# The last batch's MLP in the written order of a kernel's ending: fifteen net stages in front of it instead of eight

## The chip, the core and the metric

The kernel runs on one core of a Trainium2 chip. A core has TensorE (PE; its weight loads are shown apart as PEld), VectorE (DVE), ScalarE (ACT), GpSimd (POOL) and SyncE (SP, which here issues the loads and stores). Each engine runs its own list of instructions in order and waits for the others through semaphores. The metric is the time on the device in microseconds (us), the median of several runs. The kernel before takes 1707.11 us (three runs, 1706.67 to 1707.14).

## What is computed

An activation x of four batches (256 rows of 128 numbers each) goes through a decoder of six layers (self attention with a mask, cross attention to a context, an MLP), and then through three small attention networks, one after the other. These three are what the change moves:

```
x = decoder(ctx, x)                     # 6 layers, 16 heads of 64
# net 1 and net 3
Q, K, V = x@Wq + bq, ctx@Wk + bk, ctx@Wv + bv
x = x + (softmax(Q@K.T * scale) @ V) @ Wo + bo
# net 2
w = softmax(Q@K.T * scale, axis=1)      # over the rows of x
x = layernorm(w @ V + x) * gamma + beta
```

The batches never meet. In each batch the nets need the result of the decoder's last MLP, and each net needs the one before it.

## The kernel before, in words

In a layer the kernel walks 64 steps, one for each pair of heads: 32 of self attention and 32 of cross attention, eight for each batch. A step holds the scores of one pair, the transposes (*turn*) and values products of earlier ones, and beside them one piece of other work (a *filler*: a projection, a normalisation's transpose, half of an MLP's up product, an MLP's down product). Every engine has a function that walks the same steps and issues its own part.

The last layer's walk ends at its step 62. What is left then is written out by hand in the tuple `ENDING` (lines 85 to 92), and all four computing engines run through it in the order written. It has two kinds of entries. The named ones are the remains of the decoder:

- *heads 63*: exponentials of the last head of pair 63; *turn 62* and *turn 63*: transposes of the probabilities of these pairs; *values 60* and *values 62*: values products of two pairs each; *output 60* and *output 62*: their output projections. The last of them completes the cross attention of batch 3.
- *fill up 2* and *fill down 2*: second half of the up product, and the down product, of the MLP of batch 2.
- *bias 3*, *sum 3*, *normal 3*, *norm 3*: bias, residual sum and moments, normalisation, and transpose of the rows of batch 3 in front of its MLP; *up 3 0*, *up 3 1*, *down 3*: its MLP.

The others are bare digits. A digit is a batch, and the n-th time that it stands in the tuple it means the n-th of that batch's 18 net stages: rows, query, scores, turn, values, out for the first and third net; rows, query, scores, turn, out, gain for the second. `stages()` (line 211) makes the list from it, and `nth()` counts from the same list which value of a semaphore a stage has to wait for. So the tuple sets the order on each engine and the counts of the waits, and nothing else.

A net stage is spread over engines by the four functions `stage`. *rows*: TensorE transposes x (L685), ScalarE copies (L864), GpSimd adds the bias (L1364) or, in the second net, VectorE adds one to the values (L1071). *query*: product (L690), ScalarE copies with bias (L867). *scores*: product (L699), VectorE shifts and takes the row minimum (L1075), ScalarE takes exponentials (L873). *turn*: VectorE inverts the sums (L1082) and scales (L1085), and in the first and third net TensorE transposes (L706) and ScalarE copies (L878). *values*: product (L712) and copy (L882). *out*: product (L727) and VectorE's addition to x (L1093); in the second net the product with the values (L720), the addition, moments (L1099 to L1106), and on GpSimd root and normalisation (L1369, L1373). *gain*: VectorE (L1112, L1116).

The PSUM banks of the nets are fixed for each batch and come out of the decoder's own. Batch 0's first stage waits for the down product of batch 0 and older exponentials, batch 1's for the exponentials of heads 63, batch 2's for both copies of turn 63, and batch 3's for its own down product. *fill up 2* goes into the half of the bank that *turn 63* or *turn 62* uses; its wait follows from where it stands (`AT[task] < AT["turn 63"]`). The output of each batch is stored by SP when its third net is done.

In the tuple before, eight digits stand in front of *down 3*: batch 0's rows, query, scores and turn, batch 1's rows, query and scores, and batch 2's rows.

Of the kernel before, what the change touches and what calls it, by code (L numbers as in the profile page):

```python
# [56 lines left out]
def next_layers(kind, b, c):  # L57
# [25 lines left out]
WARM_NORMS = {STEPS + 2: 2, STEPS + 5: 3}  # L83

ENDING = (
# [6 lines left out]
)  # L92
AT = {task: STEPS + i for i, task in enumerate(ENDING) if not task.isdigit()}
LATE = {"fill up 2": ("mlp_up", 2, 1), "fill down 2": ("mlp_down", 2, 0), "norm 3": ("norm_mlp", 3, 0),
# [1395 lines left out]
```

## Time and profile before

| | |
|---|---|
| median of three runs | 1707.11 us |
| the profiled execution, its own time | 1706.3 us |
| its span in the profile | 1704.5 us |
| mean granted clock of TensorE | 0.993 |
| TensorE busy | 1640.0 us, 96% |
| VectorE busy | 1360.4 us, 80% |
| ScalarE busy | 1311.7 us, 77% |
| GpSimd busy | 1000.0 us, 59% |

The span is the profiled execution from its first to its last instruction; the rows are from that one execution. Busy time of TensorE counts pipelined matmuls whose ends are modelled. A row of the timeline gives start, length, engine, line, operation and tiles, and in brackets how long the engine was idle before it and who ended that. A row of the chain of waits is one link of the chain that ended last. The ending starts at about 1618.5 us; the last addition is at 1700.7, and the four stores follow.

### The profile page before, as it was taken

The numbers are of one execution on the slowest core, as the hardware profiler recorded it, in microseconds if no ns is written. First come the engines' busy times: TensorE is split into PE (matmuls) and PEld (weight loads), VectorE is DVE, ScalarE is ACT, GpSimd is POOL, SyncE is SP. The second block draws the span as 40 slices with busy tenths as digits, with TensorE's granted clock in tenths as the row PEclk, the third lists the DMA queues.
The fourth block names the chain that finished last, engine by engine and source line by source line (L and its number), as shares of the span: only waits on it lengthen the run. The fifth ranks groups of instructions, "written<-read, shape, count | busy, mean of one in ns | idle before, by whom it ended". The sixth has DMA issues, their size and how long they took to land. (4 is left out here: it accounts for less than half of the span.)

```text
span 1704.5 us, 51509 instructions
## 1 busy us (share of the span) xinstructions
PE 1640.0 (96%) x18680; PEld 1328.0 (78%) x18680; DVE 1360.4 (80%) x5447; ACT 1311.7 (77%) x4347; POOL 1000.0 (59%) x2083
## 2 busy tenths in 40 slices
PE   5999999999999999999999999999999999999976
PEld 4788787788777887777888777888778788877765
DVE  6988878888877888787888878888887888867735
ACT  5778887878887777887777888777887777877843
POOL 4556765556775556666555766555676555555522
PEclk9999999999999999999999999999999999999998
DMA  7100200100200010100010020010020000000000
GB/s 185 46 1 2 53 2 2 54 2 2 53 2 2 9 48 2 38 17 2 2 54 2 2 53 2 2 54 2 2 53 2 2 17 2 2 2 2 2 1 13
DMA packets 53770, 33.93 MB, mean 20 GB/s; under 512 B 21649, under 2 KB 50193, under 8 KB 53521
## 3 DMA queue, kind: packets, MB, share of 16 engines
q1 hardware_dynamic: 53520, 30.64, 6.7%
q8 instruction: 153, 2.51, 0.6%
q14 instruction: 97, 0.79, 0.1%
HBM read 30.11 MB, written 0.52 MB: 18 GB/s over the span
## 5 line engine op out<-in xcount | busy, mean ns | idle before, releaser
L1293 POOL TENSOR_SCALAR probs<-probs,row_inv 128x256 f32<-128x256 f32 x1536 | 708.7, 479 | 567.5 <-DVE row_inv L988 566.2
L813 ACT ACTIVATE probs<-scores,min_u 128x256 f32<-128x256 f32 x1536 | 711.9, 478 | 167.1 <-DVE min_u L978 166.5
L813 ACT ACTIVATION_READ_ACCUMULATOR probs<-scores,min_u 128x1 f32 x1536 | 323.3, 210 | 0.0
L978 DVE CUSTOM_DVE_ANT_0 scores<-scores,neg_self 128x256 f32<-128x256 f32 x768 | 302.1, 454 | 23.2 <-PE scores L508 17.7
L978 DVE CUSTOM_DVE_ANT_0 scores<-scores,neg_cross 128x256 f32<-128x256 f32 x768 | 302.1, 454 | 13.4 <-PE scores L508 10.3
L549 PEld LDWEIGHTS turned<-ident,probs 64*128 64x128 f32 x6144 | 225.0, 139 | 110.0 <-issue 84.8
L832 ACT ACTIVATE q_hi<-q_ps 128x512 fp32r<-128x512 f32 (+1 forms) x382 | 187.4, 490 | 126.9 <-PE q_ps L533 125.6
L549 PE MATMUL turned<-ident,probs 64*128 64x64 f32 x6144 | 274.9, 229 | 9.6 <-DVE v L1021 3.1
L993 DVE COPY probsT<-turned 128x512 f32<-128x512 f32 x384 | 261.6, 681 | 13.0 <-PE turned L549 12.3
L821 ACT ACTIVATE probsT<-turned 128x512 f32<-128x512 f32 x384 | 237.1, 617 | 27.3 <-PE turned L549 25.3
L999 DVE TENSOR_TENSOR q_lo<-q_ps,q_hi 128x512 fp32r<-128x512 f32 (+1 forms) x382 | 210.3, 551 | 56.6 <-ACT q_hi L832 55.4
L988 DVE RECIPROCAL row_inv<-row_sum 128x2 f32<-128x2 f32 x768 | 116.8, 158 | 152.2 <-ACT probs L813 143.7
L978 DVE DVE_READ_ACCUMULATOR2_ANT min_u<- 128x1 f32 x1536 | 214.3, 140 | 0.0
L570 PE MATMUL att<-probsT,src 128*64 128x256 f32 x1536 | 187.0, 385 | 0.0
L570 PE MATMUL att<-probsT,v 128*64 128x256 f32 x1536 | 187.0, 385 | 0.0
L570 PEld LDWEIGHTS att<-probsT,v 128*64 128x64 f32 x1536 | 101.9, 136 | 61.7 <-issue 14.1
L570 PEld LDWEIGHTS att<-probsT,src 128*64 128x64 f32 x1536 | 101.9, 136 | 58.0 <-issue 7.5
L508 PE MATMUL scores<-src_hi,q_hi 64*128 64x256 f32 x768 | 129.5, 321 | 9.9 <-ACT probs L813 8.3
L508 PE MATMUL scores<-q_hi 64*128 64x256 f32 x768 | 129.4, 322 | 9.2 <-ACT probs L813 8.6
L533 PE MATMUL q_ps<-tn_hi,qk_hi 128*128 128x256 f32 x380 | 127.3, 335 | 5.9 <-DVE tn_lo L1253 3.7
L826 ACT ACTIVATE attT<-att 128x512 f32<-128x512 f32 x192 | 118.7, 618 | 5.2 <-PE att L570 3.9
L508 PE MATMUL scores<-src_hi,q_lo 64*128 64x256 f32 x768 | 114.1, 278 | 0.0
(216 smaller groups left out, 3270.2 us busy)
## 6 DMA issues: line engine op xcount, KB each, us to landing
w_qkv<-in_sa_kv SPq DMA_DIRECT2D x12, 512.0 KB, 6.4
w_qkv<-in_sa_q SPq DMA_DIRECT2D x6, 512.0 KB, 4.9
w_o<-in_sa_ow SPq DMA_DIRECT2D x6, 512.0 KB, 4.0
cw<-in_ca_qT SPq DMA_DIRECT2D x6, 512.0 KB, 6.4
cw<-in_ca_ow SPq DMA_DIRECT2D x6, 512.0 KB, 7.0
cw<-in_ca_kvT SPq DMA_DIRECT2D x24, 128.0 KB, 4.5
w_up<-in_ff_w SPq DMA_DIRECT2D x6, 256.0 KB, 2.9
w_down<-in_ff_w SPq DMA_DIRECT2D x6, 256.0 KB, 3.2
```

The source lines that it names most:

```text
L508: mm = nc.tensor.matmul(scores[:, score_bank(s, j), r, :], q[half, s % 4, 0, rows_at], keys, start=(i == 0), stop=(i == 2))
L533: mm = nc.tensor.matmul(bank[:, j, :], w, tn[:, b, :], start=(i == 0), stop=(i == 2))
L549: mm = nc.tensor.transpose(turned_half(h)[:, j, k, r, :], probs[half, 2 * (s % 2) + j, r, k * P:(k + 1) * P], ident[half, half])
L570: mm = nc.tensor.matmul(att[j * D:(j + 1) * D, pair_of_two(s)], val, probsT[:, slot + j, k, :], start=(k == 0), stop=(k == RT - 1))
L813: e = nc.scalar.activation(probs[:, slot, r, :], scores[:, score_bank(s, j), r, :], ACT.Exp, bias=min_u[:, slot, r:r + 1], scale=-1.0, acc ...
L821: nc.scalar.activation(probsT_half(seg.pair(s), 1), whole_half(1), ACT.Copy).then_inc(turned_taken[1], 1)
L826: nc.scalar.activation(flat(attT[:, :, :]), att[:, :], ACT.Copy).then_inc(att_taken, 1)
L832: nc.scalar.activation(q_hi[:, s % 4, 0:n, :], bank[:, 0:n, :], ACT.Copy).then_inc(q_hi_taken, 1)
L978: d = nc.vector.tensor_tensor_reduce(out=scores[:, score_bank(s, j), r, :], in0=scores[:, score_bank(s, j), r, :], in1=neg_cross[:, b, :] ...
L993: nc.vector.tensor_copy(probsT_half(seg.pair(s), 0), whole_half(0)).then_inc(turned_taken[0], 1)
L999: nc.vector.tensor_tensor(q_lo[:, s % 4, 0:n, :], bank[:, 0:n, :], q_hi[:, s % 4, 0:n, :].bitcast(F32), ALU.subtract).then_inc(q_taken, 1)
L1293: g = nc.gpsimd.tensor_scalar(probs[:, slot, r, :], probs[:, slot, r, :], row_inv[:, slot, r:r + 1], 1.0, ALU.mult, ALU.mult)
```

## The change

Only `ENDING` changes. All its entries are the same, in another order. Fifteen digits now stand in front of *down 3*: batch 0's rows to values, batch 1's rows to out (its whole first net), and batch 2's rows to turn. *heads 63* stands first, *fill up 2* behind *turn 63* instead of in front of it, and the last eight entries are the same but for two outputs that change places.

```diff
 ENDING = (
-          "0", "turn 62", "heads 63", "values 60", "fill up 2", "turn 63", "output 60", "bias 3", "values 62",
-          "fill down 2", "1", "output 62", "0", "2", "sum 3", "normal 3", "norm 3", "0", "1", "up 3 0", "0", "up 3 1",
-          "1", "down 3", "3", "2", "1", "3", "0", "3", "2", "0", "1", "3", "2", "3", "3", "1", "0", "3", "1", "3",
-          "1", "3", "2", "3", "3", "0", "1", "0", "2", "2", "0", "3", "2", "0", "1", "3", "3", "3", "1", "2", "0",
-          "0", "3", "2", "2", "3", "0", "0", "3", "1", "2", "1", "1", "2", "2", "0", "2", "1", "0", "2", "1", "2",
-          "1", "0", "2", "1",
+          "heads 63", "turn 62", "values 60", "0", "turn 63", "1", "0", "fill up 2", "1", "output 60", "values 62",
+          "bias 3", "1", "fill down 2", "output 62", "1", "sum 3", "2", "0", "1", "normal 3", "2", "norm 3", "1", "2",
+          "up 3 0", "0", "up 3 1", "2", "0", "down 3", "0", "3", "2", "0", "3", "2", "0", "3", "0", "3", "3", "2",
+          "1", "0", "3", "1", "2", "3", "0", "3", "1", "3", "2", "1", "3", "3", "1", "0", "2", "3", "2", "1", "3",
+          "0", "3", "0", "3", "0", "3", "2", "2", "1", "3", "2", "1", "0", "2", "1", "3", "0", "2", "1", "2", "1",
+          "2", "0", "1",
 )
```

## Rows read from the trace of the kernel before

**Rows 1.** The page, first part: busy time of each engine.

```profile
PE 1640.0 (96%) x18680; PEld 1328.0 (78%) x18680; DVE 1360.4 (80%) x5447; ACT 1311.7 (77%) x4347; POOL 1000.0 (59%) x2083
```

**Rows 2.** Windows: stretch, its length, PE, PEld, DVE, ACT, POOL busy, clock, DMA.

```profile
1618.50:1643.00 24.50, 19.51 (x156) 15.55 (x155) 7.42 (x29) 11.58 (x33) 8.73 (x19) 0.93 0.00 1
1643.00:1657.50 14.50, 12.34 (x65) 9.26 (x66) 6.69 (x27) 8.23 (x22) 0.87 (x2) 1.00 0.01 2
1657.50:1676.50 19.00, 12.26 (x58) 9.42 (x57) 12.88 (x58) 7.24 (x26) 6.84 (x10) 0.91 0.00 0
1676.50:1701.20 24.70, 19.09 (x80) 14.76 (x80) 11.59 (x46) 9.85 (x28) 5.92 (x11) 0.79 0.00 1
```

**Rows 3.** Timeline of TensorE from the ending's start to batch 3's first net.

```profile
1623.36 0.71 PE L549 MATMUL turned<-ident,probs 64*128 64x64 f32 x16 [1.02 <-ACT upT L848]
...
1629.97 0.60 PE L690 MATMUL scores<-cw,e_wq 128*128 128x256 f32 x2
...
1633.32 0.66 PE L605 MATMUL att<-ident,z 128*128 128x128 f32 x2 [2.53 <-DVE z L1050]
...
1640.95 2.02 PE L643 MATMUL att<-w_down,upT 128*128 128x128 f32 x16 [0.15 <-ACT upT L848]
1643.49 0.44 PE L685 MATMUL out_ps<-ident,x 128*128 128x128 f32 x2 [0.52 <-DVE x L1062]
```

**Rows 4.** Chain of waits, in order of time: start, length, engine, tile, line.

```profile
1650.83 0.66 PE turned L706 x4
1651.49 0.92 PE att L712 x4
...
1652.96 0.71 PE out_ps L727 x4
...
1655.84 0.48 ACT cw L867
...
1656.37 1.15 PE att L699 x4
...
1657.53 0.43 DVE att L1075
...
1658.44 1.03 ACT w_qkv L873 x4
...
1659.69 0.63 DVE w_qkv L1085 x2
...
1660.37 2.06 PE out_ps L720 x8
...
1669.68 0.39 ACT cw L864
...
1670.12 0.71 PE out_ps L690 x2
...
1673.44 0.44 DVE x L1093
...
1674.87 0.33 DVE turned L1075
```

**Rows 5.** Windows of one microsecond, columns as in rows 2.

```profile
1661.00:1662.00 1.00, 1.00 (x6) 1.00 (x6) 0.00 (x0) 0.00 (x0) 0.00 (x0) 0.50 0.00 0
1691.00:1692.00 1.00, 1.00 (x4) 0.82 (x3) 0.00 (x0) 0.15 (x1) 0.00 (x0) 0.50 0.00 0
```

**Rows 6.** Timeline of ScalarE, one copy of turned probabilities.

```profile
1697.57 0.60 ACT L878 ACTIVATE cw<-scores 128x512 f32<-128x512 f32 x1 [0.63 <-PE scores L706]
```

**Rows 7.** Timeline of GpSimd, one normalisation of the second net.

```profile
1664.78 1.57 POOL L1373 TENSOR_SCALAR z<-x,mean_var,rstd 128x128 f32<-128x128 f32 x2
```

**Rows 8.** Timeline of TensorE: batch 3's last product, scores at half clock, the end.

```profile
1683.66 0.61 PE L727 MATMUL out_ps<-e_wo,w_qkv 128*128 128x128 f32 x4
...
1690.31 1.99 PE L699 MATMUL turned<-e_kT,cw 128*128 128x256 f32 x4
...
1700.08 0.61 PE L727 MATMUL scores<-e_wo,w_qkv 128*128 128x128 f32 x4
```

## Prediction

> **What bounds the kernel now.** I read the page first: TensorE is busy for 96% of the span [rows 1], so in the six layers little can be had by order. The change touches only the order of the ending, so I cut the span there into four stretches [rows 2]. From 1618.5 us to the last addition no engine is full: the PE column gives 19.51 of 24.50, 12.34 of 14.50, 12.26 of 19.00 and 19.09 of 24.70 us, and VectorE is above TensorE in one stretch only (12.88 of 19.00). The ending is thus bound by hand-overs between engines, each of which runs the written list strictly in its order. The timeline shows two such waits: batch 3's normalisation transpose starts at 1633.32 after 2.53 us without a matmul, and its rows for the first net start at 1643.49, as soon as its MLP sum is there [rows 3]. The chain of waits then goes down one net stage after the other [rows 4]. The clock column is the last thing to read: it is 0.93, 1.00, 0.91 and 0.79 of full in the four stretches [rows 2], that is 2.4 GHz with episodes of 1.2 GHz (0.50 [rows 5]) behind the emptier places.
>
> **What one stage costs.** From [rows 4], start to start: copy of the rows to query 0.44; query matmuls to their copy 0.73 at full clock (0.71 and a hand-over of 0.02); copy to scores 0.53; scores to VectorE 1.16; VectorE to the exponentials 0.91; those 1.03 and 0.02; reciprocal and scaling to the next matmul 0.88; transposes 0.66 and their copy 0.60 [rows 6]; values and their copy 1.47 together (1651.49 to 1652.96); the output product 0.71 and the addition 0.44. With the rows' own 0.4 (the 0.44 us of [rows 3]) a net of the first or third kind is about 10.2 us of latency. On TensorE it blocks only about 3.3 us, because neighbours overlap. The middle net puts in place of turn and values the product, then addition and moments of 1.4 us on VectorE (1673.44 to 1674.87 [rows 4]), a root and 1.57 us on GpSimd [rows 7], and some 1.1 us of gain on VectorE, the last taken as two pairs of the same width as the moments' pair: about 12.3 us. Three nets are 33 us, and batch 3's MLP sum is there at 1643.4, so a perfect order would end near 1676 instead of 1700.7. There is room.
>
> **The change part by part.** Nothing is added or removed: no instruction, no DMA, no wait of another kind. SP's queue keeps its order, batch by batch, and its four stores wait for all batches' last sums anyhow. All work is the last layer's tail.
>
> First, *heads 63* now stands at the front of ScalarE's list, and *fill up 2* behind *turn 63*. In the kernel before, turn 63 shares a bank with fill up 2 and had to wait 1.02 us for its eviction, until 1623.36 [rows 3]; now it waits for the last scaling on GpSimd alone, whose exponentials are no longer behind batch 0's copy and turn 62's. I get turn 63 at 1621.95, 1.4 us earlier, and nothing of that reaches the end, because seven more net stages come in between it and the MLP.
>
> Second, seven stages more stand before *down 3*: batch 1's turn, values and out, batch 2's query, scores and turn, and batch 0's values. I walked through the lists by hand: a stage starts on an engine when the one written before it there has ended and when its input is there, with the durations above. In this walk values 62 ends at 1627.5, batch 1's scores at 1628.4, batch 2's down product at 1630.3; output 62 ends at 1631.1; VectorE first scales batch 1, which is written before *sum 3*, and has the moments of batch 3 at 1633.3; GpSimd's root ends at 1634.0; the normalisation stands behind batch 0's scores on VectorE and ends at 1634.9. So norm 3 is late by 1.7 us (1635.0 against 1633.32). ScalarE has batch 0's exponentials, batch 1's values and batch 2's query in front of its copy, another 0.4; up 3 0 starts at 1638.2, up 3 1 at 1640.25, and down 3 runs from 1642.5 to 1644.4 against 1640.95 to 1643.0. **The batch that all wait for loses 1.4 us.** Batch 3 is not the end, though: before, its last output product is at 1683.66 while the last one of all is at 1700.08 [rows 8], so 16 us of slack cover the 1.4. With that cover gone it costs 1.4.
>
> Third, behind down 3 there are 57 stages left instead of 64. TensorE's pace there before was (1700.7 - 1643.0) / 64 = 0.90 us a stage; seven fewer would be 6.3, less the 1.4: 4.9 us by that rough count. The walk through the lists gives more. In it (full clock) batch 0's scores of the middle net end at 1649.3; TensorE waits 2.1 us for batch 3's turn; rows of batches 2 and 1 wait behind that until 1653.7 though batch 2's were ready at 1648; three score products end at 1660.0; VectorE then owes batch 0's moments, three shifts and two scalings, so batch 3's middle product starts at 1662.8 (2.8 us empty) and batch 1's ends at 1664.6; VectorE's two moments, a gain, a scaling and a gain make the next start 1668.65 (4 us empty); rows of batches 3 and 0 for the last net at 1669.7; batch 2's gain ends at 1676.75, behind batch 3's turn; the rows of batches 2 and 1 follow at once and need 11.5 us more, the three last outputs one behind the other. The last addition starts at 1688.25 instead of 1700.73: 12.5 us earlier, **were the clock full throughout**.
>
> Fourth, the clock. The stretches behind 1643 had 0.91 over 19.0 us and 0.79 over 24.7 us [rows 2]. At two levels that is 3.4 and 10.4 us at half clock, 13.8 in all, in which matmuls took twice their time: 6.9 us, nearly all on the chain (the same 4 score matmuls: 1.15 us at full [rows 4], 1.99 at half [rows 8]). My walk has none of it. Its bounds are 0 and, if the clock never rose, the whole of TensorE's work once more: 12.34 + 12.26 + 19.09 - 6.9 = 36.8 us for 64 stages, 33 for 57, which at half is 65.5 us from 1644.4, an end at 1710. I take the same 6.9 as before, the nearest case, because the empty places are as many though two are longer. The rule of the Trainium skill, "TensorE: Matmul & The Clock Gate", section "What's actually happening", is that the throttled clock is the default and activity releases it. By that rule it speaks against this change wherever the new order has longer empty places, as at 1664.6; the trace agrees in kind, 0.50 following a wait [rows 5].
>
> **Sum.** -12.5 + 6.9 = -5.6 us. Against the profiled execution, 1706.3 us (span 1704.5 and 1.8 around it), that is 1700.7; the median of the runs is 1707.11, 0.8 higher, so 1701.5 us is forecast.
>
> **Rivals.** *A, the clock takes the gain.* The two long empty places keep TensorE at 1.2 GHz for half or more of the ending. Between no half clock (1688.25) and nothing else (1710) an even share gives 1699.1, a gain of 1.6: 1705.5 us. For it: VectorE, not TensorE, sets the pace between 1660 and 1676, and half clock has followed each such place. Against it: before, the half-clock share behind 1643 is 13.8 of 58 us, 24%. The case that VectorE's order alone sets the end and the moves cancel belongs here too.
>
> *B, slower.* One mechanism, the same clock from the MLP on: norm 3 now has small gaps on both sides (0.5, 0.4 and 1.0 us), and if the clock falls there and stays down, up and down products double and all 57 stages drag. It decides, against 0.2%, from an end at 1704.1, which on the line above is (1704.1 - 1688.25) / 21.75 = 73% of the stretch at half clock; at 85% the end is 1706.7, hence 1713 us.
>
> *C, the walk holds at full clock*: 12.5 less 1 for small hand-overs, 1695.5 us. Against it: every comparable gap before cost an episode.
>
> *D, the order does not do what it says:* the seven stages are written earlier but wait for batch 1's exponentials and hold everything behind them. Their inputs are there (batch 0's query runs at 1629.97 [rows 3], while batch 0's rows stand first in the list, in front of turn 62), so I leave this a part of A.
>
> **How the numbers follow.** About 0.2%, 3.4 us, is what can be told from no change here. Forecast (gains of 3.4 to 9 us) 0.57; C 0.12; A 0.23; B 0.08. Hence faster 0.69, same 0.23, slower 0.08. The range takes the forecast's 5.6 with some 5 us either way: down to 1696.5, near C, up to 1706.5, past A; it leaves out part of C and B. The walk's own error (a missed order on one engine, hand-overs of 0.04 to 0.3 us that I set to the nearest row) is 2 to 3 us.
>
> **What would show it.** Right: down 3 of batch 3 starts at about 1642.5 and norm 3 at 1635, both later than before; batch 1's first net is complete before down 3 instead of fourteen places behind it; TensorE has empty places of 3 to 4 us before the middle products of batches 3 and 2; clock about 0.8 to 0.9 in the last 25 us; the last addition near 1695. Wrong: batch 3's last output product among the last to start by its data and not by its place (then the 1.4 us was not covered); the clock at half over most of the ending (A, B); or the last net of batches 1 and 2 starting no earlier than before, which would mean that VectorE or GpSimd sets the pace and my count of its work between 1657 and 1676 is short.

## The result and the profile after

The changed kernel takes 1697.28 us (median of six runs, 1696.68 to 1700.09), beside 1707.12 us for the kernel before: the ratio estimated from all runs is 0.9948 (the medians alone give 0.9942), with a 95% interval of 0.9935 to 0.9961. It is faster by 0.52% (0.39 to 0.65%), and the time lies inside the forecast range, 4.2 us below the forecast. The profiled execution took 1697.41 us, its span 1695.6.

The page of the changed kernel, first part, beside [rows 1]: as many instructions, and 7 us less of a busy TensorE.

```profile
PE 1632.7 (96%) x18680; PEld 1323.6 (78%) x18680; DVE 1360.3 (80%) x5447; ACT 1312.7 (77%) x4347; POOL 1005.4 (59%) x2083
```

Windows, columns as in [rows 2]. The first three are of the changed kernel: from the ending's start (1.85 us behind the start of pair 63's score matmuls, as 1618.50 is in the kernel before) to the end of *down 3*, from there to the rows of batches 1 and 2 for the third net, and from those rows to the last addition. The fourth is the kernel before, from the same rows to its last addition.

```profile
1620.50:1645.72 25.22, 23.00 (x184) 18.40 (x183) 9.95 (x40) 14.49 (x42) 8.73 (x19) 1.00 0.00 1
1645.72:1680.40 34.68, 23.49 (x116) 18.46 (x115) 22.49 (x99) 14.08 (x46) 12.27 (x18) 0.90 0.00 1
1680.40:1692.20 11.80, 10.35 (x60) 8.66 (x60) 5.46 (x21) 7.38 (x20) 1.70 (x4) 1.00 0.00 0
```

```profile
1685.90:1701.15 15.25, 12.59 (x52) 9.57 (x52) 6.31 (x25) 6.75 (x18) 1.79 (x4) 0.78 0.00 0
```

Up to the end of *down 3* TensorE is busy for 23.00 of 25.22 us at full clock. Before, it was 19.51 of 24.50 at 0.93 [rows 2]. Behind it, the middle stretch takes 34.68 us where the kernel before had 42.9 (1643.0 to 1685.9), and the last one 11.80 us at full clock where it had 15.25 at 0.78, although two more stages of batch 3 stand in it.

Executions do not reach the ending at the same time; of the 2.0 us between these two, 1.9 are there at the first scores of the first layer (15.14 and 17.03 us). So I measure the ending from one common event, the start of pair 63's score matmuls, to the end of the last addition. This is one window for each kernel; first the kernel before, then the changed one.

```profile
1616.65:1701.15 84.50, 65.06 (x383) 50.71 (x378) 40.25 (x164) 37.81 (x109) 23.30 (x43) 0.90 0.00 1
```

```profile
1618.65:1692.20 73.55, 58.69 (x382) 47.23 (x378) 39.58 (x164) 36.86 (x109) 23.63 (x43) 0.95 0.00 1
```

The ending shrank from 84.50 to 73.55 us, 10.95 us; 2.0 of these are given back because this execution came to the ending at 1618.65 and not at 1616.65. The clock's share is in the same two rows: 0.90 of 84.5 us is 16.9 us at half clock, and 0.95 of 73.55 is 7.4. These are one execution of each kernel.

TensorE in the changed kernel, to be laid beside [rows 3] and [rows 8]:

```profile
1623.51 0.71 PE L549 MATMUL turned<-ident,probs 64*128 64x64 f32 x16
...
1636.57 0.41 PE L605 MATMUL att<-ident,z 128*128 128x128 f32 x2 [0.35 <-DVE z L1050]
...
1643.77 1.95 PE L643 MATMUL att<-w_down,upT 128*128 128x128 f32 x16
...
1646.24 0.44 PE L685 MATMUL out_ps<-ident,x 128*128 128x128 f32 x2
...
1648.11 0.71 PE L727 MATMUL turned<-e_wo,w_qkv 128*128 128x128 f32 x4
...
1652.99 0.66 PE L706 MATMUL out_ps<-ident,w_qkv 128*128 128x128 f32 x4 [2.01 <-DVE w_qkv L1085]
...
1665.42 1.16 PE L720 MATMUL out_ps<-v,w_qkv 128*128 128x128 f32 x8 [2.37 <-DVE w_qkv L1085]
...
1671.22 1.58 PE L720 MATMUL turned<-v,w_qkv 128*128 128x128 f32 x8 [3.75 <-DVE w_qkv L1085]
...
1679.49 0.66 PE L706 MATMUL out_ps<-ident,w_qkv 128*128 128x128 f32 x4 [2.01 <-DVE w_qkv L1085]
...
1684.83 0.61 PE L727 MATMUL out_ps<-e_wo,w_qkv 128*128 128x128 f32 x4
...
1690.67 1.06 PE L727 MATMUL scores<-e_wo,w_qkv 128*128 128x128 f32 x8
```

All times from here on, called "into the ending", are counted from pair 63's scores. Norm 3 is at 17.9 us (16.7 before), down 3 at 25.1 (24.3 before), batch 3's first rows at 27.6 (26.8 before): later, as forecast. The row at 1648.11 is batch 2's first out, 29.5 us into the ending. Before, it was at 48.5:

```profile
1665.18 0.61 PE L727 MATMUL turned<-e_wo,w_qkv 128*128 128x128 f32 x4
```

Three of the four waits of 2 to 4 us stand where the walk had them; for the fourth, at 1679.49, the walk gave no length.

### The profile page after: what moved, and what is told of

Same layout as the page of the kernel before. It is cut to its first block and busy times, and to the rows that moved or that the text cites. A ratio compares the mean times of both kernels' runs of the same rounds, so it can differ in the third digit from the quotient of the medians.

```text
span 1695.6 us, 51509 instructions
## 1 busy us (share of the span) xinstructions
PE 1632.7 (96%) x18680; PEld 1323.6 (78%) x18680; DVE 1360.3 (80%) x5447; ACT 1312.7 (77%) x4347; POOL 1005.4 (59%) x2083
## 5 line engine op out<-in xcount | busy, mean ns | idle before, releaser
L978 DVE CUSTOM_DVE_ANT_0 scores<-scores,neg_cross 128x256 f32<-128x256 f32 x768 | 302.5, 456 | 13.1 <-PE scores L508 10.3
```

What stands on the lines that cost most here:

```text
L978: d = nc.vector.tensor_tensor_reduce(out=scores[:, score_bank(s, j), r, :], in0=scores[:, score_bank(s, j), r, :], in1=neg_cross[:, b, :] ...
```

## The experiments

Twelve kernels, in three groups. Each group ran beside the kernel before on its own chip, which took 1705.40, 1706.10 and 1705.75 us there, so I compare by ratios to it: 0.9948 is the changed kernel. Where medians of different chips are compared below, this is said by "by the medians", and up to 1.7 us between them can be the chip (the kernel before took 1707.12 us beside the changed one).

**Undoing parts of the order.** e1 has only the first entries of the change:

```diff
-          "0", "turn 62", "heads 63", "values 60", "fill up 2", "turn 63", "output 60", "bias 3", "values 62",
+          "heads 63", "turn 62", "values 60", "0", "turn 63", "fill up 2", "output 60", "bias 3", "values 62",
...
```

> The kernel before with only its first entries as in the changed one: heads 63 first, fill up 2 behind turn 63; eight net stages stay in front of down 3. Theory (order of the front counts little): TensorE loses its 1.02 us wait for the eviction of fill up 2, so norm 3 and down 3 of batch 3 come 1 us earlier, and the end with them by 0 to 1 us: 1706 to 1707 us. Rival (the front alone explains the gain): 5 us or more, 1702 us or less.

Measured: 1705.41 us, ratio 0.9998 (0.9989 to 1.0006). The first entries are worth nothing measurable, the lower end of what was expected. TensorE's wait of 1.02 us at turn 63 shrank to one of 0.69 at fill up 2, and norm 3 still waited 2.54 us.

e2 undoes the headline alone: the seven stages go behind down 3, all else stays changed.

```diff
-          "bias 3", "1", "fill down 2", "output 62", "1", "sum 3", "2", "0", "1", "normal 3", "2", "norm 3", "1", "2",
-          "up 3 0", "0", "up 3 1", "2", "0", "down 3", "0", "3", "2", "0", "3", "2", "0", "3", "0", "3", "3", "2",
+          "bias 3", "1", "fill down 2", "output 62", "sum 3", "2", "0", "normal 3", "norm 3", "up 3 0", "0", "up 3 1",
+          "down 3", "1", "1", "2", "1", "2", "2", "0", "0", "3", "2", "0", "3", "2", "0", "3", "0", "3", "3", "2",
...
```

> The changed kernel with the seven additional net stages put back right behind down 3, all else as changed: eight in front. Theory (the seven stages fill TensorE's waits ahead of the MLP, the rest of the order is worth the remainder): down 3 ends 2 to 3 us earlier than in the changed kernel, but seven stages of 0.7 to 0.9 us stand in front of batch 3's first net stage; the end is 3 to 5 us later, 1700 to 1702 us. Rival (the tail's order alone brings the gain): within 1 us of the changed kernel, 1697 to 1698. Rival (the headline is everything): all 10 us lost, 1707.

Measured: 1709.81 us, ratio 1.0033 (1.0020 to 1.0046): slower than the kernel before, and past every rival. More is lost than the change brings. Its runs lie in two groups, four from 1707.8 to 1709.8 us and three from 1713.8 to 1715.3, with mean clocks of 0.993 to 0.995 and of 0.990; the traced execution (1713.76) is of the second. Its ending, as one window:

```profile
1615.43:1708.54 93.11, 70.05 (x384) 56.13 (x378) 40.32 (x164) 37.83 (x109) 23.41 (x43) 0.82 0.00 1
```

It is 93.11 us long, at a clock of 0.82: 33.5 us at half clock. Down 3 itself runs at half clock, 3.75 us instead of 1.95, behind a wait of 1.02:

```profile
1640.66 3.75 PE L643 MATMUL att<-w_down,upT 128*128 128x128 f32 x16 [1.02 <-ACT upT L848]
```

e3 keeps the changed front with down 3 and takes the order of the kernel before behind it; e4 does the reverse. The lines of the code are shown from *down 3* on and broken anew; the rest follows in the same way.

```diff
 e3, behind down 3 of the changed kernel
-          "down 3", "0", "3", "2", "0", "3", "2", "0", "3", "0", "3", "3", "2", "1",
+          "down 3", "3", "3", "3", "0", "3", "3", "3", "0", "3", "1", "3", "1", "3",
...
 e4, behind down 3 of the kernel before
-          "1", "down 3", "3", "2", "1", "3", "0", "3", "2", "0", "1", "3", "2", "3",
+          "1", "down 3", "1", "1", "2", "1", "2", "2", "0", "0", "3", "2", "0", "3",
...
```

> The changed kernel up to and with down 3, then the remaining 57 net stages in the order in which the kernel before has them. Theory: seven fewer stages behind the MLP at 0.90 us less the 1.4 us that down 3 is late, 4.9 us gained: 1702 us. Rival (the tail's order brings the gain): no gain, 1706 to 1707. Rival (headline is everything): 1697.

Measured: 1709.00 us, ratio 1.0018 (1.0009 to 1.0027), clock 0.85 over an ending of 89.05 us in the traced execution, which is the slowest of its eleven (1711.59).

> The kernel before up to and with down 3, then the remaining 64 net stages in the changed kernel's order; the seven that it has in front stand first behind down 3. Against the run with the seven put back it differs only in the first entries. Theory: 1701 to 1703 us, at most 1 us behind that run. Rival (the tail's order brings nothing without the seven in front): 1706 to 1708.

Measured: 1707.75 us, ratio 1.0013 (1.0005 to 1.0022). My theory is wrong in both: fifteen in front with the old tail is slightly slower than before, and so is the new tail with eight in front. Only the two together gain. It stayed open whether that is the clock or the order.

**Holding the clock.** To tell this I gave TensorE additional products in its empty places. They repeat a query product into a PSUM bank that nobody reads at that time, so they add work and change no result. The places are listed by (net, stage, batch):

```diff
+BUSY = {(1, 'scores', 0): ('a', 4), (1, 'scores', 2): ('a', 5), (1, 'out', 1): ('b', 8), (2, 'scores', 0): ('a', 4)}
...
+            def keep_busy(net, name, b):
+
+                if (net, name, b) in BUSY:
+                    kind, n = BUSY[net, name, b]
+                    bank = {"a": e_a[b], "b": e_b[b], "q": q_ps}[kind]
+                    w = 0 if kind == "q" else b
+                    for _ in range(n):
+                        nc.tensor.matmul(bank[:, 0, :], e_wq[:, net, :], e_xT[:, w, :], start=True, stop=True)
...
                     stage(*task)
+                    keep_busy(*task)
```

That is e6, on the changed kernel. e5, e7 and e10 have the same function on the kernel before, on e2 and on e3, each with products at its own empty places; e7 has four more behind *norm 3*.

> The kernel before with 17 additional query products on TensorE, written into a bank that is free there, at four of its empty places (5 behind batch 2's rows, 4 behind its first values, 5 behind its middle scores, 3 behind batch 3's last output). They add work and move nothing. Theory (the clock takes a good part of the ending): the episodes at 1.2 GHz shrink from some 16 us to a few, and the ending is up to 8 us shorter, 1698 to 1702 us. Rival (the clock is hidden behind the other engines): no gain, or 1 to 3 us slower by the added products, 1706 to 1709.

Measured: 1702.78 us, ratio 0.9979 (0.9970 to 0.9989).

> The changed kernel with 21 such products in its four longest empty places. Theory: it has only 7 us at half clock, so at most 3.5 us come back, less what products overrun their place: 1694 to 1698 us; the distance to the kernel before with products is 5 to 6 us, the worth of the order at a held clock. Rival (the distance between the two kernels was all clock): both kernels with products within 2 us of each other.

Measured: 1693.82 us, ratio 0.9929 (0.9915 to 0.9942).

> The changed kernel with the seven stages put back behind down 3, with 34 such products in seven of its empty places. Without them it took 1709.8 us and showed 33 us at half clock in its ending. Theory (most of what the seven stages cost there is clock): 8 to 13 us faster than without the products, 1697 to 1702 us, and still 4 to 6 us behind the changed kernel with products. Rival (the loss is the order's own waits): within 3 us of 1709.8.

Measured: 1704.64 us, ratio 0.9992 (0.9983 to 1.0000).

> The changed kernel up to down 3 and the order of the kernel before behind it, with 15 products in four empty places. Without them it took 1709.0 us and showed 28 us at half clock. Theory (clock made it slow, fifteen in front is worth its own): 9 to 12 us faster, 1697 to 1700, between the two kernels with products (1702.8 and 1693.8). Rival (fifteen in front brings nothing without the changed tail): 1703 or more.

Measured: 1704.44 us, ratio 0.9994 (0.9986 to 1.0003). The windows of the endings of e5, e6, e7 and e10, in this order, show that the clock stayed up in these executions of the first three, and nearly so in e10:

```profile
1617.04:1695.46 78.42, 65.24 (x416) 50.74 (x412) 40.37 (x164) 37.73 (x109) 23.46 (x43) 1.00 0.00 1
```

```profile
1616.77:1688.21 71.44, 64.92 (x426) 52.68 (x420) 39.81 (x164) 36.56 (x109) 23.77 (x43) 1.00 0.00 1
```

```profile
1617.87:1698.81 80.94, 71.10 (x452) 57.40 (x446) 40.48 (x164) 37.19 (x109) 23.54 (x43) 1.00 0.00 1
```

```profile
1617.19:1699.40 82.21, 66.91 (x412) 51.68 (x408) 40.23 (x164) 37.22 (x109) 23.38 (x43) 0.98 0.00 1
```

So there are two answers. The clock is real and costs something in each order: the products bring 3 to 5 us by the medians (1706.1 to 1702.8 for the order before, 1697.3 to 1693.8, 1709.8 to 1704.6, 1709.0 to 1704.4). But the pattern stays when it is held: eight in front and old tail 1702.8, eight and new tail 1704.6, fifteen and old tail 1704.4, fifteen and new tail 1693.8. Again only the whole gains: 9.0 us by the medians, 7.0 by the windows (78.42 less 71.44). The windows are the cleaner measure. That execution of e5 was the shortest of its nine, but seven of the nine had a mean clock of 0.997 to 0.999, so e5's median still has some half clock in it somewhere in the program, while four of e6's five were at 1.00. The endings thus part the gain: of the 10.95 us between the two traced endings, 7.0 are the order, and 4.0 are the clock, since at full clock the kernel before is 6.1 us shorter (84.50 less 78.42) and the changed one 2.1 (73.55 less 71.44).

Why both are needed shows in the rows of TensorE. In e10, with fifteen in front and the old tail, batch 2's first net is prepared up to its turn early, and then stands until the old tail comes to its values and out (its lines are one higher than in the code above):

```profile
1666.77 0.61 PE L728 MATMUL turned<-e_wo,w_qkv 128*128 128x128 f32 x4
```

With pair 63's scores at 1617.19 this is 49.6 us into the ending, as late as before (48.5; 45.8 in e5) and 20 us behind the changed kernel (29.5). Batch 2 was the laggard of the kernel before, and a tail written for a late batch 2 keeps it late. In e7, with the seven stages right behind down 3, the fault is the other one. Batch 3's first rows stand behind them:

```profile
1655.17 0.38 PE L686 MATMUL out_ps<-ident,x 128*128 128x128 f32 x2
```

With pair 63's scores at 1617.87 they start 37.3 us into the ending instead of 27.6 (in e4, without products, at 38.4). The seven are links of batch 1's and batch 2's chains, so they cost their latency there, some 1.4 us each, and not the 0.6 us that a stage keeps TensorE busy (36.8 us for 64).

**Trying to go on.** e8 takes up a place that the trace of the changed kernel shows. VectorE is idle for 1.25 us at 1666.62, yet batch 2's scaling (1670.55) stands behind two sets of moments and a gain. e8 moves batch 2's middle turn and out forward:

```profile
1664.75 0.62 DVE L1085 TENSOR_SCALAR w_qkv<-w_qkv,e_inv 128x256 f32<-128x256 f32 x2
1666.62 0.42 DVE L1093 TENSOR_TENSOR x<-out_ps,x 128x256 f32<-128x256 f32 x1 [1.25 <-PE out_ps L720]
...
1670.55 0.62 DVE L1085 TENSOR_SCALAR w_qkv<-w_qkv,e_inv 128x256 f32<-128x256 f32 x2
```

```diff
-          "1", "0", "3", "1", "2", "3", "0", "3", "1", "3", "2", "1", "3", "3", "1", "0", "2", "3", "2", "1", "3",
+          "1", "0", "3", "1", "2", "3", "0", "3", "1", "3", "2", "1", "3", "2", "3", "1", "2", "0", "3", "1", "3",
```

> The changed kernel with batch 2's turn of the middle net written in front of batch 3's and batch 1's out, and its out right behind batch 1's. VectorE stood idle for about 1.2 us there (1665.38 to 1666.62), and TensorE then for 3.75 us, because batch 2's scaling stood behind two sets of moments and a gain. Theory: TensorE's long wait goes, batch 2's gain is no longer late, and the episode at half clock behind it goes too: 2 to 5 us faster than the changed kernel, 1692 to 1695. Rival (gains of batches 0 and 3 come later by the third set of moments, 1.4 us, and the end follows them): same or 1 us slower, 1697 to 1698.5.

Measured: 1699.02 us, ratio 0.9957 (0.9945 to 0.9970), not to be told from the changed kernel. The wait of 3.75 us did not go, it moved: the three outputs now run together, and TensorE then waits 4.05 us for the gain of batch 3. The clock took more than in the changed kernel's trace:

```profile
1616.39:1695.08 78.69, 63.63 (x384) 51.20 (x378) 39.76 (x164) 37.10 (x109) 23.40 (x43) 0.87 0.00 1
```

e9 is e8 with 19 products in four empty places.

> The changed kernel with batch 2's middle turn and out earlier, as in the run without products (1699.0 us, 20 us of its ending at half clock), with 19 products in four empty places. Theory (that order is good, its clock is not): at a held clock it is 1 to 2 us faster than the changed kernel with products (1693.8): 1692 to 1693. Rival (the later gains of batches 0 and 3 cost): 1694 to 1696.

Measured: 1694.05 us, ratio 0.9931 (0.9919 to 0.9943), the same as e6. At a held clock (1.00 over an ending of 71.75 us) this order is neither better nor worse; the rest of e8's time was clock.

e11 puts four more stages in front:

```diff
-          "up 3 0", "0", "up 3 1", "2", "0", "down 3", "0", "3", "2", "0", "3", "2", "0", "3", "0", "3", "3", "2",
+          "up 3 0", "0", "up 3 1", "2", "0", "0", "2", "0", "2", "down 3", "3", "3", "0", "3", "0", "3", "3", "2",
```

> The changed kernel with four more stages in front of down 3 (batch 0's out and its rows of the middle net, batch 2's values and out), nineteen in all, no products. Theory: TensorE's gaps in front of down 3 are used up by now (the longest is 0.64 us), so down 3 and batch 3 come 1.5 to 2.5 us later; with 6 us between batch 3's last output and the end this costs nothing at first, and what the four take is off the tail: 1696 to 1700 us. Rival (more in front is always better, 1.3 us a stage as from eight to fifteen): 1692 to 1693. Rival (batch 3 decides): 1700 or more.

Measured: 1699.88 us, ratio 0.9965 (0.9953 to 0.9977). Down 3 starts 28.5 us into the ending instead of 25.1, at 1644.15 in this row, with pair 63's scores at 1615.62:

```profile
1644.15 1.95 PE L643 MATMUL att<-w_down,upT 128*128 128x128 f32 x16
```

All of batch 3 is late by this 3.4 us, and so is the end: its last output and the last two of all,

```profile
1685.14 0.61 PE L727 MATMUL out_ps<-e_wo,w_qkv 128*128 128x128 f32 x4
...
1690.98 1.06 PE L727 MATMUL scores<-e_wo,w_qkv 128*128 128x128 f32 x8
```

start 3.3 us later into the ending than the changed kernel's (69.5 and 75.4 against 66.2 and 72.0). By the medians the end is 2.6 us later, though the two intervals overlap. More in front is not better: from fifteen on, TensorE has no wait above 0.64 us left there to fill.

e12 keeps only the products behind the two places where the changed kernel's clock fell:

```diff
-BUSY = {(1, 'scores', 0): ('a', 4), (1, 'scores', 2): ('a', 5), (1, 'out', 1): ('b', 8), (2, 'scores', 0): ('a', 4)}
+BUSY = {(1, 'scores', 0): ('a', 4), (1, 'out', 1): ('b', 8)}
```

> The changed kernel with 12 products in only two places, those behind which its profiled run fell to half clock (4 behind batch 0's middle scores, 8 behind batch 1's middle out). Theory (these two episodes are the clock's whole price): 1693.5 to 1695 us, as with products in four places. Rival (episodes turn up at the other two empty places instead): 1695.5 to 1697.

Measured: 1693.93 us, ratio 0.9930 (0.9918 to 0.9942). By the medians twelve products do as much as 21, but they do not hold the clock in every execution. Three of the six had a mean clock of 1.00. The traced one was the slowest, 1696.02 us, and in it the rival came true: half clock followed the two other empty places, which have no products now. The window of its ending, the wait in front of batch 3's middle product, and one microsecond behind each of the two places:

```profile
1616.94:1690.79 73.85, 63.92 (x406) 51.96 (x402) 39.80 (x164) 36.63 (x109) 23.45 (x43) 0.95 0.00 1
```

```profile
1662.49 1.16 PE L721 MATMUL out_ps<-v,w_qkv 128*128 128x128 f32 x8 [2.37 <-DVE w_qkv L1096]
```

```profile
1664.00:1665.00 1.00, 1.00 (x7) 1.00 (x6) 0.90 (x6) 0.00 (x0) 0.00 (x0) 0.50 0.00 0
1678.00:1679.00 1.00, 1.00 (x6) 0.91 (x5) 0.21 (x1) 0.69 (x2) 0.69 (x2) 0.50 0.00 0
```

The kernels e6, e9 and e12 are the fastest here, 3.2 to 3.5 us under the changed kernel by the medians; their intervals (up to 0.9942 or 0.9943) overlap the lower end of the changed kernel's (0.9935), so the three agreeing runs say more than any one of them.

## Why the prediction was right

**Direction and size of the order.** The walk through the lists gave the last addition 12.5 us earlier than 1700.73, at full clock. Nearest to it is e6, whose ending is 71.44 us against 84.50: 13.1 us. This is one execution of each, and e6 has 21 products more. The 12.5 us are not the worth of the order alone. The walk set a kernel at full clock against one with its half clock in it; less the 6.9 us that the prediction gave back, 5.6 is the order's part, against 7.0 measured between e5 and e6. That the landmarks below agree within about 1 us fits the walk's premise, that each engine runs the written list in order and the durations of one trace carry over.

**Its landmarks.** Waits of TensorE were forecast at 2.1, 2.8 and 4 us and measured at 2.01, 2.37 and 3.75. Norm 3 was to be 1.7 us late and is 1.2; down 3 was to end 1.4 us late and does so by 0.8. Turn 63 was to be 1.4 us earlier and is 1.85 (4.86 into the ending against 6.71); that this would not reach the end fits e1, where the end did not move. The reason that the prediction gave for it, seven more stages in between, e1 does not test, since it has none of the seven.

**The slack of batch 3.** Its last out is at 1684.83 and the last two of all begin at 1690.67, so 6 us of the 16 are left. The prediction held that such a distance covers a late MLP. No run shows this, and e11 speaks against it: down 3 came 3.4 us later there, the distance stayed at 6 us, and the end came 3.3 us later. TensorE's four long waits in the tail were the same there (2.01, 2.37, 3.74 and 2.02 us), which fits that the stages written behind batch 3's wait their turn behind it, so that a distance to the end is no slack. The forecast did not suffer by it, since the walk itself had the late MLP in it.

**The clock, the term that was mis-sized.** I added the 6.9 us that the kernel before loses behind 1643. The changed kernel's trace has 7.4 us at half clock in its whole ending, so at most 3.7 us lost; at full clock its ending is 2.1 us shorter by the windows (e6), and by the medians products bring 3.5 us. The term was thus 4.8 us too large by the windows and 3.4 by the medians. In the windows this and the 0.6 us of the walk make up the whole error (5.6 us forecast, 10.95 measured); the times missed by less, 4.2 us by the medians, in part because the traced execution that I had to go by came to its ending 2.0 us earlier than that of the changed kernel. The sentence behind the term, "the empty places are as many", was true and did not carry: not each of them costs an episode. Windows of one microsecond of the changed kernel show it:

```profile
1656.00:1657.00 1.00, 1.00 (x6) 0.89 (x5) 0.00 (x0) 0.85 (x3) 0.00 (x0) 0.50 0.00 0
...
1666.00:1667.00 1.00, 1.00 (x12) 1.00 (x11) 0.38 (x1) 0.00 (x0) 0.00 (x0) 1.00 0.00 0
...
1673.00:1674.00 1.00, 0.95 (x5) 0.55 (x4) 0.93 (x5) 0.69 (x2) 0.38 (x1) 0.50 0.00 0
```

The wait of 2.01 us at 1652.99 was followed by 0.50, that of 2.37 us at 1665.42 by 1.00, that of 3.75 at 1671.22 by 0.50, and that of 2.01 us at 1679.49 again by full clock. Nor is that fixed by the length of the wait or by its place. The same wait of 2.37 us, at the same place, was followed by full clock here and in e11 and by 0.50 in e12, and half clock followed the wait of 2 us at the last net's turn in e11 and e12 and not here. So a single trace tells where this clock can fall, and not what the place costs in the next execution.

By the rule of the Trainium skill that I weighed ("TensorE: Matmul & The Clock Gate", section "What's actually happening": activity releases the throttle), products in the empty places should hold the clock; the traced endings of e5, e6, e7 and e9 agree, at 1.00, and that of e10 nearly, at 0.98.

**The rough count.** 0.90 us for each of seven stages gave 4.9 us, too little, and the expectations of e2, e3 and e4 were built on it. That was the weak step of the reasoning: a stage's price depends on the chain it delays. e7 (10.8 us behind e6 by the medians, 9.5 by the windows, at 1.00 in both) and e10 (10.6 behind) show that the count has no meaning by itself. A smaller slip: the terms that the prediction gives for one net add up to 10.0 us, not 10.2; no number of the forecast hangs on it.

**The rivals.** A (the clock takes the gain) did not happen. e3 and e2 have 27 and 33.5 us at half clock in their traces, but their orders gain nothing with products either (e10, e7), so the clock is not what took their gain. B (slower) did not happen here; e2 shows its mechanism, with the up products of batch 3 and down 3 at half clock, yet e7 says that most of e2's loss was the order. C (gain without the clock) is e6, by means of products. D (the early stages wait and hold everything behind them) did not happen: in front of down 3 TensorE never waits above 0.64 us. What e3 and e10 show is a case that no rival named: the stages are early, and the list behind does not take them up.

## What to carry to other kernels

When several chains share engines that run one written list, move a stage with what follows it in its chain: a stage made early helps only as far as the next link of that chain stands early too, and a stage put in front of the lagging chain costs its latency, not its busy time. A delay that the written order hands on is not covered by a distance to the end. Walk the lists with durations from the trace; counting stages at an average pace misled by a factor of two here. Look at the granted clock of the thin stretches as well, in more than one execution, and try cheap products where TensorE stands empty: 12 of them brought 3.4 us by the medians.

## What was not expected

Neither half of the change gains: 1.0018 and 1.0013 against 0.9948 for both. One and the same kernel can lie far apart in clock: e2's seven runs go from 1707.8 us at a mean clock of 0.995 to 1715.3 at 0.990, and e12's traced ending had half clock at places where the changed kernel's had none. So the 20.5 us at half clock of e8's trace, against 7.4 in the changed kernel's, need not be a property of its order. And products that do nothing for the result make every order faster that they were tried on, by 3.3 to 5.2 us by the medians.
